# Bias key's attention weight: nine of sixteen head pairs go through VectorE squares and DRAM instead of GpSimd and TensorE

### What is the reference?

```python
# x (4,256,256), c (4,512,256): first a one-head attention of width 256 over c, then
def cross_attention(h, c, ...):            # 16 heads of 128
    qh, kh, vh = h @ wq + bq, c @ wk + bk, c @ wv + bv
    kh = concat(kh, bias_k); vh = concat(vh, bias_v)      # one more key per head
    weights = softmax(qh @ kh.T / sqrt(128))
    return (weights @ vh) @ wo + bo
x = x + alpha * attention0(x, c)
x = x + cross_attention(layer_norm(x), c)   # layer 1
x = x + cross_attention(layer_norm(x), c)   # layer 2
x = x + gelu(layer_norm(x) @ w_fc1 + b_fc1) @ w_fc2 + b_fc2
```

### Which lines change?

In pairs 5, 6, 7 and 10 to 15 the weight takes another way. VectorE multiplies `eb` by `rz` into column 0 of a 128x(2x32) tile, between the reciprocal and the scaling of the probabilities, and after the scaling transposes that tile in 32x32 squares, which leaves the weights in rows 0, 32, 64 and 96. SyncE stores these four rows to DRAM and reads them back repeated on all 128 partitions (1 KB each). ScalarE forms `v_add` from that SBUF tile, behind the first exponential of the step instead of at its start. The other seven pairs keep GpSimd's spreading and TensorE's transposes.

```diff
--- before.py
+++ after.py
@@ -71,6 +71,7 @@
 
 
 STEPS = PAIRS + 1
+SQUARE = 32
 DOWN_SPLIT = 6
 DOWN_BEHIND = 4
 DOWN_COLUMNS = (HALF, DOWN_SPLIT * D - HALF)
@@ -96,6 +97,24 @@
 def layer_of(n):
 
     return (n - 1) // PAIRS, (n - 1) % PAIRS
+
+
+THROUGH_DRAM = (5, 6, 7, 10, 11, 12, 13, 14, 15)
+
+
+def through_dram(n):
+
+    return n in THROUGH_DRAM
+
+
+def stored_through(n):
+
+    return sum(m <= n for m in THROUGH_DRAM)
+
+
+def spread_through(n):
+
+    return n - stored_through(n)
 
 
 def heads_before(n):
@@ -139,6 +158,7 @@
     pair_row_dram = dram("query_rows", [LAYERS * PAIRS, PW])
     key_row_dram = dram("key_rows", [LAYERS * PAIRS, 2 * PW])
     key_shift_dram = dram("key_shift_rows", [LAYERS * PAIRS, PW], "Internal")
+    bias_weight_dram = dram("bias_weight_rows", [LAYERS * PAIRS, QN // SQUARE, 2 * SQUARE], "Internal")
     row_dram = dram("stage_bias_rows", [LAYERS + 1, D])
     out_dram = dram("out", [QN, D], "ExternalOutput")
 
@@ -205,6 +225,10 @@
         xn = result = xT_raw
 
         spread, mix_sum, v_add = (sb(name, [P, 2, QN]) for name in ("spread", "mix_sum", "v_add"))
+
+
+        weight_columns, weight_rows = sb("weight_columns", [QN, 2, SQUARE]), sb("weight_rows", [QN, 2, 2, SQUARE])
+        weight_spread = sb("weight_spread", [P, 2, QN // SQUARE, 2, SQUARE])
         last_mix_sum = cT_raw[:, PW:3 * PW].rearrange("p (n h q) -> p n h q", n=2, h=2)
         last_v_add = cT_raw[:, 0:PW].rearrange("p (h q) -> p h q", h=2)
         last_x_ps = columns(pT_ps[:, 2:4])[:, 0:2 * QN].rearrange("p (h q) -> p h q", h=2)
@@ -246,6 +270,7 @@
         d_cT, d_key_rows, d_key_shift = sem("d_cT"), sem("d_key_rows"), sem("d_key_shift")
         d_raw = [[sem(f"d_raw_{s}{i}") for i in range(RAW_SLOTS[half])] for half, s in enumerate(("kq", "vo"))]
         d_pair_rows = [sem(f"d_pair_rows{i}") for i in range(ROW_SLOTS)]
+        d_weight_out, d_weights = sem("d_weight_out"), [sem(f"d_weights{i}") for i in range(2)]
 
         consts_ready, c_in_lo, vd_ready, key_shift_ready, products_ready, spread_ready, rstd_ready, pool_chain = (
             sem(s) for s in ("consts_ready", "c_in_lo", "vd_ready", "key_shift_ready", "products_ready", "spread_ready", "rstd_ready", "pool_chain"))
@@ -255,8 +280,8 @@
         cT_hi, c_in_hi, first_vo_ready, first_keys_hi, first_mix_ready, q_hi, g_hi, k_hi, exp_done, eb_done, first_probsT_front, t_hi, c_copied, v_add_done, x_hi, gelu_done = (
             sem(s) for s in ("cT_hi", "c_in_hi", "first_vo_ready", "first_keys_hi", "first_mix_ready", "q_hi", "g_hi", "k_hi", "exp_done", "eb_done", "first_probsT_front", "t_hi", "c_copied", "v_add_done", "x_hi", "gelu_done"))
 
-        chain, cT_lo, first_keys_lo, q_rows_ready, q_lo, g_lo, k_lo, lb_ready, shift_ready, probs_ready, rz_ready, first_probsT_back, t_lo, last_c_copied, mix_full, x_lo, x_added, stage_bias_used = (
-            sem(s) for s in ("dve_chain", "cT_lo", "first_keys_lo", "q_rows_ready", "q_lo", "g_lo", "k_lo", "lb_ready", "shift_ready", "probs_ready", "rz_ready",
+        chain, cT_lo, first_keys_lo, q_rows_ready, q_lo, g_lo, k_lo, lb_ready, shift_ready, probs_ready, rz_ready, weight_rows_ready, first_probsT_back, t_lo, last_c_copied, mix_full, x_lo, x_added, stage_bias_used = (
+            sem(s) for s in ("dve_chain", "cT_lo", "first_keys_lo", "q_rows_ready", "q_lo", "g_lo", "k_lo", "lb_ready", "shift_ready", "probs_ready", "rz_ready", "weight_rows_ready",
                              "first_probsT_back", "t_lo", "last_c_copied", "mix_full", "x_lo", "x_added", "stage_bias_used"))
         x_centred, down_hi, down_lo, gelu_hi, gelu_lo = (sem(s) for s in ("x_centred", "down_hi", "down_lo", "gelu_hi", "gelu_lo"))
         warm_ready, var_ready, xn_ready, h_hi, h_full_ready, h_lo, result_ready = (
@@ -324,6 +349,19 @@
                     sp.wait_ge(d_key_shift, 16)
                 sp.dma_start(pair_rows[:, n % ROW_SLOTS, 0], pair_row_dram[n - 1].partition_broadcast(P)).then_inc(d_pair_rows[n % ROW_SLOTS], 16)
                 sp.dma_start(pair_rows[:, n % ROW_SLOTS, 1], key_shift_dram[n - 1].partition_broadcast(P)).then_inc(d_pair_rows[n % ROW_SLOTS], 16)
+
+            def store_weight(n):
+
+                sp.wait_ge(weight_rows_ready, stored_through(n))
+                sp.dma_start(bias_weight_dram[n - 1], weight_rows[0:QN:SQUARE, stored_through(n) % 2].rearrange("a h q -> a (h q)")).then_inc(d_weight_out, 16)
+
+            def spread_weight(n):
+
+                sp.wait_ge(d_weight_out, 16 * stored_through(n))
+                if stored_through(n) > 2:
+                    sp.wait_ge(v_add_done, n - 2)
+                sp.dma_start(weight_spread[:, stored_through(n) % 2].rearrange("p a h q -> p (a h q)"),
+                             bias_weight_dram[n - 1].rearrange("a r -> (a r)").partition_broadcast(P)).then_inc(d_weights[stored_through(n) % 2], 16)
 
             def load_stage_bias(k):
                 if k:
@@ -358,12 +396,16 @@
             load_rows(4)
             load_rows(5)
             for n in range(1, UP_BLOCK):
+                if through_dram(n):
+                    store_weight(n)
                 if n < PAIRS - 1:
                     load_rows(n + 5)
                 elif n == first_pair(1):
                     load_rows(n + 3)
                 if n >= first_pair(1) and n + 4 < UP_BLOCK:
                     load_rows(n + 4)
+                if through_dram(n):
+                    spread_weight(n)
                 if n + 3 < BLOCKS:
                     load_half(n + 3, 1)
                 if n + 6 < BLOCKS:
@@ -388,6 +430,7 @@
             nc.gpsimd.affine_select(out=ident[:], in_=ident[:], compare_op=ALU.not_equal, fill=1.0, base=0,
                                     pattern=[[-1, P]], channel_multiplier=1)
             nc.gpsimd.memset(minus_half[:], -0.5)
+            nc.gpsimd.memset(weight_columns[:], 0.0)
             nc.gpsimd.memset(ones[:], 1.0).then_inc(consts_ready, 1)
             pool.wait_ge(consts_ready, 1)
 
@@ -425,8 +468,8 @@
             def spread_weights(n):
 
                 pool.wait_ge(rz_ready, n)
-                if n > 1:
-                    pool.wait_ge(bc_done, n - 1)
+                if spread_through(n) > 1:
+                    pool.wait_ge(bc_done, spread_through(n) - 1)
                 for h in range(2):
                     ins = nc.gpsimd.tensor_scalar(spread[:, h], ones[:], eb[:, n % 2, h:h + 1], rz[:, n % 2, h:h + 1], ALU.mult, ALU.mult)
                 ins.then_inc(spread_ready, 1)
@@ -467,7 +510,8 @@
                     bias_products_of(n0 + 1)
                 for a in range(PAIRS):
                     n = n0 + a
-                    spread_weights(n)
+                    if not through_dram(n):
+                        spread_weights(n)
                     if n == 1:
                         split_lo(n0 - 1 + AHEAD[1], 1)
                     if (2 if KEY_PAIRS[l] > AHEAD[0] else 1) <= a and n - 1 + AHEAD[0] < UP_BLOCK:
@@ -573,9 +617,14 @@
                 l, i = layer_of(n)
                 if 1 < n < LAST:
                     act.wait_ge(mix_full, n - 1)
-                act.wait_ge(bc_done, n)
+                if through_dram(n):
+                    act.wait_ge(d_weights[stored_through(n) % 2], 16 * ((stored_through(n) + 1) // 2))
+                else:
+                    act.wait_ge(bc_done, spread_through(n))
                 for h in range(2):
-                    ins = nc.scalar.activation(v_add_of(n)[:, h], bcast_ps[:, h], ACT.Identity, bias=vec(l, BV, 2 * i + h),
+                    weight = weight_spread[:, stored_through(n) % 2, :, h] if through_dram(n) else bcast_ps[:, h]
+                    to = v_add_of(n)[:, h].rearrange("p (a q) -> p a q", q=SQUARE) if through_dram(n) else v_add_of(n)[:, h]
+                    ins = nc.scalar.activation(to, weight, ACT.Identity, bias=vec(l, BV, 2 * i + h),
                                                scale=vd[:, l, 2 * i + h:2 * i + h + 1])
                 ins.then_inc(v_add_done, 1)
 
@@ -652,7 +701,7 @@
                     split_hi(2, 1)
                 for a in range(STEPS):
                     n = n0 + a
-                    if 1 <= a and n - 1 < LAST:
+                    if 1 <= a and not through_dram(n - 1) and n - 1 < LAST:
                         value_biases(n - 1)
                     if n == LAST - 1:
                         down_weights_hi(0)
@@ -672,6 +721,8 @@
                         probsT_hi(n) if n < LAST else last_probsT_hi()
                     if a + 1 < PAIRS:
                         exps(n + 1, 0)
+                    if 1 <= a and through_dram(n - 1):
+                        value_biases(n - 1)
                     if a == 0:
                         queries_hi(n + 2)
                     elif a < PAIRS and a != PAIRS - 2 and n - 1 + AHEAD[1] < UP_BLOCK:
@@ -781,10 +832,17 @@
                 link(ins)
                 nc.vector.reciprocal(rz[:, s], zsum[:, s]).then_inc(rz_ready, 1)
                 dve.wait_ge(rz_ready, n)
```

(14 more changed lines are left out.)

### Where does the old version spend its time?

How to read it: one execution, slowest core, us unless ns; L and a number is a source line. 1 busy time by engine, 2 the same in 40 slices (tenths; PEclk the granted TensorE clock), 3 DMA queues, 4 the chain that set the end, 5 groups by cost and what they waited for, 6 DMA issues and landing times.

```text
span 204.4 us, 5229 instructions; the slowest of 8 cores (203.5 to 204.4 us)
## 1 busy us (share of the span) xinstructions
PE 197.5 (97%) x1337; PEld 177.5 (87%) x1337; DVE 133.6 (65%) x338; ACT 124.8 (61%) x294; POOL 96.6 (47%) x145
## 2 busy tenths in 40 slices
PE   7989999999999999999999999999999999999894
PEld 6758677999989898989988878999998989899683
DVE  0045888889876767587525789888875756754361
ACT  2157657686757575777763654877783837777051
POOL 1107498566663575557671413376752422534300
PEclk9999999999999999999999999999999999999999
DMA  4999895049763737335160026356853303030000
GB/s 88 326 301 290 201 363 118 7 70 320 253 185 93 193 101 165 102 103 169 41 205 0 17 63 170 119 156 109 224 160 105 103 2 107 0 103 3 0 0 29
DMA packets 11611, 26.38 MB, mean 129 GB/s; under 512 B 1440, under 2 KB 6320, under 8 KB 11584
## 3 DMA queue, kind: packets, MB, share of 16 engines
q1 hardware_dynamic: 11584, 26.05, 45.2%
HBM read 25.90 MB, written 0.15 MB: 127 GB/s over the span
## 4 chain that ended last, share of the span: by engine, by line
PE 91%; DVE 3%; issue 2%; ACT 1%; POOL 1%; DVEq 0%; ACTq 0%; POOLq 0%
PE cmix_ps L1165 21%; PE scores_ps L996 19%; PE x_bank L1002 8%; PE pT_ps L1126 7%; PE pT_ps L996 6%; PE q_bank L996 6%; PE g_ps L1002 4%; PE scores_ps L1257 3%; PE g_ps L996 2%; PE q_bank L1031 2%; PE pT_ps L1146 2%; PE scores_ps L1002 2%; PE cmix_ps L996 1%; PE x_bank L996 1%; PE pT_ps L1002 1%
## 5 line engine op out<-in xcount | busy, mean ns | idle before, releaser
L1165 PE MATMUL cmix_ps<-probsT,c_parts 128*128 128x256 f32 x360 | 50.0, 288 | 0.1
L1165 PEld LDWEIGHTS cmix_ps<-probsT,c_parts 128*128 128x128 f32 x360 | 45.1, 190 | 0.4 <-issue 0.3
L401 POOL TENSOR_TENSOR w_kq_parts<-raw_kq,w_kq_parts 128x256 fp32r<-128x256 f32 x42 | 30.1, 744 | 13.2 <-ACT w_kq_parts L612 7.1
L401 POOL TENSOR_TENSOR w_o_parts<-raw_vo,w_o_parts 128x256 fp32r<-128x256 f32 x32 | 22.9, 738 | 22.3 <-ACT w_o_parts L500 22.3
L431 POOL TENSOR_SCALAR spread<-ones,softmax_stats 128x128 f32<-128x128 f32 x32 | 20.6, 651 | 24.2 <-DVE softmax_stats L782 24.2
L548 ACT ACTIVATE probs<-scores_ps,softmax_stats 128x512 f32<-128x512 f32 x33 | 22.7, 691 | 11.2 <-DVE softmax_stats L769 8.8
L760 DVE TENSOR_REDUCE softmax_stats<-scores_ps 128x1 f32<-128x512 f32 x33 | 22.6, 684 | 5.6 <-PE scores_ps L996 5.1
L796 DVE TENSOR_TENSOR probsT<-pT_ps,probsT 128x512 fp32r<-128x512 f32 x30 | 19.3, 686 | 10.3 <-ACT probsT L569 9.8
L423 POOL TENSOR_TENSOR bias_products<-q_rows,pair_rows_sb 128x256 f32<-128x256 f32 x16 | 12.5, 780 | 18.7 <-DVE q_rows L735 17.1
L996 PE MATMUL scores_ps<-cT_parts,gS 128*128 128x512 f32 x84 | 20.4, 391 | 0.0
L569 ACT ACTIVATE probsT<-pT_ps 128x512 fp32r<-128x512 f32 x30 | 16.3, 595 | 5.4 <-PE pT_ps L1126 4.9
(11 more groups left out here) (193 smaller groups left out, 368.2 us busy)
## 6 DMA issues: line engine op xcount, KB each, us to landing
raw_vo<-weights SPq DMA_DIRECT2D x19, 512.0 KB, 5.3
raw_kq<-weights SPq DMA_DIRECT2D x18, 512.0 KB, 7.5
pair_rows_sb<-query_rows SPq DMA_DIRECT2D x16, 128.0 KB, 3.9
pair_rows_sb<-key_shift_rows SPq DMA_DIRECT2D x16, 128.0 KB, 5.7
raw_kq<-first_weights SPq DMA_DIRECT2D x2, 256.0 KB, 4.4
cT_raw<-cT SPq DMA_DIRECT2D x1, 512.0 KB, 6.0
c_raw<-c_rows SPq DMA_DIRECT2D x1, 512.0 KB, 8.5
stage_bias<-stage_bias_rows SPq DMA_DIRECT2D x3, 128.0 KB, 6.2
```

Of the source, the lines that this page charges most:

```text
L401: ins = nc.gpsimd.tensor_tensor(wS[half][:, n % SLOTS[half], LO, to], raw[half][:, n % RAW_SLOTS[half], at], wS[half][:, n % SLOTS[half], ...
L1165: ins = nc.tensor.matmul(cmix_ps[:, j], cS[:, s, c, j * P:(j + 1) * P], probsT[:, part, c], start=(c == 0 and (part, s) == (HI, LO)), stop ...
```

### How fast was the old version?

| | |
|---|---|
| median of 3 runs | 206.05 us (206.0 to 211.58) |
| the profiled execution | 205.96 us, span 204.4 us, granted clock 1.0 on every core |
| TensorE matmul / weight loads busy | 197.5 us (97%) / 177.5 us (87%) |
| VectorE busy | 133.6 us (65%) |
| ScalarE busy | 124.8 us (61%) |
| GpSimd busy | 96.6 us (47%) |
| all loads | 26.38 MB, 129 GB/s mean |

### What was predicted before the run?

The prediction took the kernel to be bound by TensorE. From 206.05 us it took 1.9 us for the removed transposes and added 0.3 us for VectorE's work, giving 204.4 us, range 203.3 to 206.6.

### Did it help?

Change in run time: -0.4%.

| | before | after |
|---|---|---|
| median of 22 runs | 206.1 us | 205.45 us |
| profiled execution / its span | 205.96 / 204.4 us | 205.53 / 204.0 us |
| ratio | | 0.996, 95% interval 0.9947 to 0.9972 |
| TensorE matmul / weight loads busy | 197.5 / 177.5 us | 195.8 / 174.8 us |
| VectorE busy | 133.6 us | 136.1 us |

A forecast was written before the change was run, and what follows sets the result against it.

The forecast's parts named there:

- TensorE binds and runs without a gap: Pair loop: 91% of the chain that ended last is TensorE's own work, one product following the next without a gap.
- A pair of transposes is worth 0.21 us: Context mix of nine pairs: dropping two pipelined 128x128 transposes frees 0.21 us of TensorE's time each, 1.9 us in all.
- VectorE's additions are mostly absorbed: Nine pairs: product (about 0.17 us) fits 0.7 us of slack, transpose delays next maximum by 0.2 us; 0.3 us charged in all.
- The trip through DRAM is in time: Store and repeated read, at most 5.7 us each: weights land likely at 153 to 155, at worst 158.4; needed at 157.7.
- ScalarE's biases move behind the first exponential: ScalarE in the pair loop: biases move behind the exponential that starts at 149.11, ahead of an idle stretch; no cost charged.
- that slack, which the forecast counted on: Mid-loop pair: scaling ends at 146.74, TensorE's transposes of it start at 147.44; the 0.7 us between takes VectorE's added product.

### Why the gain came out at half of the forecast

The main cause: in the last step but one of the pair loop, ScalarE forms `v_add` of pair 14 between the two exponentials of pair 16, the last. It starts the second one 0.77 us later (1.43 us behind the first, where it was 0.66 us), and that goes in full into TensorE's path. With only this one piece of work moved back to the start of its step, TensorE reached the last pair's second group of transposes 0.8 us earlier than in the change (116.9 us after the start of the fourth pair's mix, against 117.7 us; before, 118.4 us), and the kernel's cores at full clock took 1.70 us less than before (1.54 to 1.88). For the change as it is the time of the slowest core, on another chip, fell by 0.8 us. With the piece doubled, the stretch from TensorE's product with x to these transposes grew by another 0.78 us.

- **TensorE binds and runs without a gap: right.** In mid-loop it stayed so. The new waits of the change's making stand where the pairs end: 0.38 us ahead of the last pair's transposes, some 0.3 us between the first two of them, and 0.2 us around an output projection at the end of layer 1.
- **A pair of transposes is worth 0.21 us, and not twice its 0.27 us duration: right.** The stretch around them went from 3.09 to 2.88 us, and on core 2 each of the nine changed pairs moved TensorE ahead by 0.20 to 0.22 us, 1.9 us in all. The Trainium skill, "Perfetto Trace Analysis", Identifying the Most-Contended Engine, states that the busy share of matmuls is no good measure of how near TensorE is to its limit, since matmuls are pipelined, and that the busy share of the weight loads is one of those to use instead. The trace agrees for this pair: its two loads together show 0.25 us and its two matmuls 0.27 us each, and 0.21 us came free.
- **VectorE's additions are mostly absorbed: right, and the 0.3 us charged for them was too much.** The product took 0.16 us and the 32x32 transpose of 128x64 took 0.235 us. With all additions in place and nothing removed, the time did not move (-0.07 us, -0.26 to +0.10), and TensorE reached the last pair's transposes 0.06 us later.
- **The trip through DRAM is in time: right, but with less to spare than was thought.** In the profiled execution no read of the weights came too late. But where the forecast had the weights land 6 to 8 us after VectorE had them ready, and 11.4 us at worst, the trips of pairs 11 and 12 took 10.2 and 10.1 us from the store's issue on core 7 (139.25 to 149.46, 146.94 to 157.07). The read of pair 11 landed 0.08 us before ScalarE used it. The read alone took 5.9 us to land (median), near the 5.7 us taken from a like load; it was the store that took up to 5.5 us instead of 1.7 us.
- **ScalarE's biases move behind the first exponential, ahead of an idle stretch, and so cost nothing: the step that failed.** It was read from one pair in mid-loop and taken for all nine. There it is true; the changed kernel in the step of pair 14, where `v_add` of pair 13 is formed (core 7):

```profile
168.68 0.69 ACT L592 ACTIVATE probs<-scores_ps,softmax_stats 128x512 f32<-128x512 f32 x1
...
169.34 0.88 ACT L627 ACTIVATE v_add<-weight_spread,vecs_sb,vd 128x128 f32<-128x128 f32 x2
...
171.03 0.69 ACT L592 ACTIVATE probs<-scores_ps,softmax_stats 128x512 f32<-128x512 f32 x1 [0.29 <-DVE softmax_stats L820]
```

The second exponential waits for VectorE's second maximum in any case, with 0.29 us of ScalarE idle left. In the last step but one of a layer VectorE takes both maxima before the first exponential, so the second exponential follows at once, with no idle time between; what stands there delays the sums, the reciprocal and the scaled probabilities. And behind that step TensorE has no scores of a further pair in front of the transposes: before the change it reached them about 0.1 us after the second half was scaled, so the slack was next to nothing. In mid-loop the scaling ends 0.7 us before TensorE's transposes start; that slack, which the forecast counted on, did not hold there either.

The account, as the lead of the changed kernel on the one before (core 2, counted from the fourth pair's mix):

| where | change of the lead |
|---|---|
| nine pairs of transposes | +1.9 us |
| end of layer 1, from pair 7's mix to behind the output projection | -0.2 us |
| between pairs 9 and 10, as with the additions alone | -0.06 us |
| last pair, up to its second group of transposes | -0.9 us |
| left | 0.7 us |

The time measured fell by 0.8 us (0.6 to 1.1). Of the 0.9 us at the last pair, 0.8 us came back with `v_add` of pair 14 early. The other 0.1 us stayed: TensorE gets there earlier by pair 15's transposes, and the chain that feeds it does not. At the end of layer 1 the order of instructions is the same, and `v_add` of pair 6 delays the output projection: TensorE's lead falls by 0.2 us there in every version that forms `v_add` of pair 6 behind the first exponential, and not with the additions alone. No run undid that one by itself.

That the lost part is not spread over the nine pairs is shown by the version with seven as well: without pairs 14 and 15 it gained 1.28 us (1.05 to 1.50), and from the fourth pair's mix to the last pair's second group of transposes it gained 1.2 us where all nine gain 0.75 us.

What stays open is a wait in the start, ahead of everything the account covers and told in the last section. In the profiled execution of the change it put four cores 0.65 us back, the slowest among them, and in that of the kernel before none. How much of the 0.8 us measured on the slowest core it took is not known.

### What carries over to other kernels?

A slack read in one turn of a pipelined loop holds for the turns that have the same order of instructions; the last turns before a layer ends have another, and each needs a reading of its own. When an off-path instruction is moved, ask of every turn which instruction it now stands ahead of, and whether that one was waiting anyhow. And a lead gained on the binding engine is kept only where the chain that feeds it at the end can come earlier by the same amount.

### What did the runs show of the hardware?

VectorE and GpSimd can hold each other up by most of an instruction, and a few hundredths of a microsecond decide who waits. In the kernel before, with VectorE first (core 1), and in the changed kernel, with GpSimd first (core 7):

```profile
27.89 0.68 DVE L867 TENSOR_TENSOR w_kq_parts<-raw_kq,w_kq_parts 128x512 fp32r<-128x512 f32 x1
27.95 1.21 POOL L423 TENSOR_TENSOR bias_products<-q_rows,pair_rows_sb 128x256 f32<-128x256 f32 x1
```

```profile
27.78 0.75 POOL L466 TENSOR_TENSOR bias_products<-q_rows,pair_rows_sb 128x256 f32<-128x256 f32 x1
27.81 1.27 DVE L925 TENSOR_TENSOR w_kq_parts<-raw_kq,w_kq_parts 128x512 fp32r<-128x512 f32 x1
...
29.55 0.36 PE L1054 MATMUL q_bank<-w_kq_parts,hT_parts 128*128 128x256 f32 x1 [0.59 <-DVE qS L797]
```

Whoever started second took some 0.5 us longer, and where it was VectorE, TensorE waited 0.59 us. In the two profiled executions VectorE was the late one on no core before and on four of eight after. In the traces of the three versions read at full clock (one piece of ScalarE's work moved back, seven pairs, the additions alone) it was so on one of four cores each. The Trainium skill, "SBUF — State Buffer", Who interferes with whom, states that VectorE's `tensor_tensor` with both inputs in SBUF contends with GpSimd's reads, and that the order of issue decides who blocks. Both instructions here read SBUF, and the durations agree: VectorE's goes from 0.68 to 1.27 us when it comes second, and GpSimd's from 0.75 to 1.21 us. Whether the change makes this case more frequent, or whether it is the chance of that execution, is open: no run was made on it. From TensorE's first product of this stretch, at about 24.6 us, to the fourth pair's mix took 39.5 to 39.6 us on every full-clock core where VectorE came first, in every version of the kernel that was traced, and 40.2 us where GpSimd did, with the additions alone too.

The store of four rows, 1 KB, took some 1.7 us from its issue to the issue of the read that waits for it in most pairs of the changed kernel, and up to 5.7 us in pairs 11 to 13. Loads issued between the two do not explain it alone: on core 7 the two repeated rows lay between store and read both at pair 5, where it took 1.7 us (69.89 to 71.57), and at pair 11, where it took 4.2 us (139.25 to 143.41), and at pair 13, with nothing between, it took 4.8 us. What does is not shown.
